# A four-layer graph-attention stack: another order for the last three attentions, and powers of row A moved forward

## The diff under test

Four things change. (1) In step 15 the scores of B15 (`gram`, with ScalarE's copies and VectorE's leaky) are made between the tiles of C13, not after them. (2) Step 16 is written out: the head of C14 is made among the transposes of B15, then B15 is weighed, then all of C14, and the head of C15 (transposes, values, highest) is made among the tiles of C14; before, half of C14 was weighed ahead of B15 and half behind it. (3) So that C14 and C15 can be in work together, C15 uses the buffers and PSUM places of attention A, which is done by then (`home`), and writes its quotients into an xB buffer (`quotients`); its first four tiles are summed together, step by step as each row of weights comes (`weigh_half`). (4) In every step, ScalarE's first half `row_power("A", i + 1, 0)` stands ahead of the second half of `normed("B", i)` and not behind it.

```
+            def home(x, b):
+                return "A" if x == "C" and b == B - 1 else x
+            def quotients(b):
+                return quo if b < B - 1 else xB[B % 2]
...
 # VectorE
+                    def middle_and_last():
+                        b = B - 1
+                        new, old = xC[b % 3], xB[b % 2]
+                        shares("C", b - 2, 3)
+                        highest_share("C", 2)
+                        lower(b, 0)
+                        columns("C", b - 1)
+                        lower(b, 1)
+                        exponents("C", b - 1)
+                        lower(b, 2)
+                        factors("C", b - 1)
+                        lower(b, 3)
+                        lower(b, 4)
+                        weights("C", b - 1, 0)
+                        weights("C", b - 1, 1)
+                        lower(b, 5)
+                        lower(b, 6)
...
+                        shares("C", b - 1, 2)
+                        columns("C", b)
+                        exponents("C", b)
+                        shares("C", b - 1, 3)
+                        highest_share("C", 2)
+                        factors("C", b)
+                    def last():
+                        b = B - 1
+                        for j in range(T):
+                            weights("C", b, j)
+                        shares("C", b, 0)
+                        shares("C", b, 1)
+                        elu_positive(b - 1)
+                        elu_negative(b - 1)
+                        shares("C", b, 2)
...
 # ScalarE
+                    def gram_beside_last(b):
+                        new = xC[(b - 1) % 3]
+                        high_scores(b)
+                        scaled("C", b - 2, 0)
+                        normed("C", b - 1, new, 0)
+                        scaled("C", b - 2, 1)
+                        normed("C", b - 1, new, 1)
+                        keep_scores(b, 0)
+                        keep_scores(b, 1)
+                        scaled("C", b - 2, 2)
+                        keep_scores(b, 2)
+                        score_exps(b, 0)
+                        for j in range(3, T):
+                            keep_scores(b, j)
+                        score_exps(b, 1)
+                        score_exps(b, 2)
+                    def middle_and_last():
+                        b = B - 1
+                        new = xC[b % 3]
+                        scaled("C", b - 2, 3)
+                        relu_hT("C", b - 1, "A", B)
+                        for j in range(3, T):
+                            score_exps(b, j)
+                        exps("C", b - 1)
+                        row_power("C", b - 1, 0)
+                        row_power("C", b - 1, 1)
...
                         if nextA:
                             exps("A", i + 1)
+                        if nextA and i != 0:
+                            row_power("A", i + 1, 0)
                         if AA:
                             normed("B", i, newB, 1)
                         if nextA and i != 0:
-                            row_power("A", i + 1, 0)
                             row_power("A", i + 1, 1)
...
 # TensorE
+                    def weigh_half(x, b):
+                        y = home(x, b)
+                        for m in range(PARTS // 2):
+                            take(free_q, m, S[x, "quo"], b * PARTS + m + 1)
+                        pe.wait_ge(S[x, "prod"], b + 1)
+                        for j in range(T):
+                            pe.wait_ge(S[x, "wts"], b * T + j + 1)
+                            for c in range(T // 2):
+                                last = nc.tensor.matmul(Q_SLOTS[c // 2][:, c % 2, 0:PW], wts[y][:, j, c * P:c * P + P], hP[y][:, j, :],
+                                                        start=(j == 0), stop=(j == T - 1))
+                                if j == T - 1:
+                                    last.then_inc(S[x, "tile"], 1)
+                    def gram_beside_last(b):
+                        turn_h("B", b, hV[b % 2], free_p, 0, "lo")
+                        for c in range(T):
+                            weigh("C", b - 2, c)
+                            for j in ((), (), (), (0,), (1,), (2, 3), (4, 5), (6, 7))[c]:
+                                gram(b, j)
+                    def middle_and_last():
+                        b = B - 1
+                        turn_h("C", b - 1, hN, free_q, 0, "hT")
+                        turn_rows(b, 0, 1)
+                        values("C", b - 1, free_q, 0, T)
+                        turn_rows(b, 1, 2)
+                        highest("C", b - 1, free_q, 1)
+                        turn_rows(b, 2, 3)
+                        rows("C", b - 1, free_q, 0)
+                        turn_rows(b, 3, 5)
+                        rows("C", b - 1, free_q, 1)
+                        turn_rows(b, 5, 7)
+                        for c in range(T):
+                            weigh("B", b, c)
+                        for c in range(T):
+                            weigh("C", b - 1, c)
+                            if c == 4:
+                                turn_h("C", b, hN, free_p, 1, "hT")
+                            if c == 5:
+                                values("C", b, free_p, 0, T)
+                            if c == 6:
+                                highest("C", b, free_p, 1)
+                        rows("C", b, free_p, 0)
+                        rows("C", b, free_p, 1)
                     def run(i):
+                        if i == B:
+                            return middle_and_last()
+                        if i == B + 1:
+                            weigh_half("C", B - 1)
+                            for c in range(T // 2, T):
+                                weigh("C", B - 1, c)
+                            return
...
-                        if i == B:
-                            for k0, k1 in GROUPS_T:
-                                turn_rows(i - 1, k0, k1)
-                            for c in range(T // 2):
-                                weigh("C", i - 2, c)
-                            for c in range(T):
-                                weigh("B", i - 1, c)
-                            for c in range(T // 2, T):
-                                weigh("C", i - 2, c)
-                            return
```

More of the change, by code:

```diff
@@ L899, in columns @@
                         dve.wait_ge(S[x, "wh_made"], b + 1)
+                        y = home(x, b)
                         for banks, places, tiles in GROUPS:
-                            nc.vector.tensor_copy(cols[x][:, tiles, :].rearrange("p (a t) k -> p a t k", a=banks.stop - banks.start),
-                                                  VALUES[x][:, banks, places, P:VW])
+                            nc.vector.tensor_copy(cols[y][:, tiles, :].rearrange("p (a t) k -> p a t k", a=banks.stop - banks.start),
+                                                  VALUES[y][:, banks, places, P:VW])
@@ L909, in exponents @@
                         dve.drain()
[L911 to L915, removed]
+                        nc.vector.tensor_scalar(us[y][:, :], cols[y][:, :, 1], top[:, 0:1], US_MAX, ALU.add, ALU.min).then_inc(S[x, "us"], 1)
@@ L917, in factors, with lowest @@
+                        nc.vector.tensor_scalar(te[y][:, :], cols[y][:, :, 0], top[:, 0:1], None, ALU.subtract).then_inc(S[x, "te"], 1)
+                    def lowest(x, b):
+                        nc.vector.tensor_tensor(rec_top[:, 3, :], rec_top[:, 3, :], least[home(x, b)][:, :], ALU.max)
                     def factors(x, b):
                         dve.wait_ge(S[x, "exp"], b + 1)
+                        y = home(x, b)
                         for banks, places, tiles in GROUPS:
                             a, t = banks.stop - banks.start, places.stop
-                            e = hP[x][:, tiles, P:PW].rearrange("p (a t) d -> p a t d", a=a)
@@ L922, in factors @@
-                            last = nc.vector.tensor_tensor(hP[x][:, tiles, 0:P].rearrange("p (a t) d -> p a t d", a=a),
-                                                           VALUES[x][:, banks, places, 0:P], e.to_broadcast([P, a, t, P]), ALU.mult)
+                            e = hP[y][:, tiles, P:PW].rearrange("p (a t) d -> p a t d", a=a)
+                            last = nc.vector.tensor_tensor(hP[y][:, tiles, 0:P].rearrange("p (a t) d -> p a t d", a=a),
+                                                           VALUES[y][:, banks, places, 0:P], e.to_broadcast([P, a, t, P]), ALU.mult)
@@ L933, in weights @@
                             dve.wait_ge(S[x, "s_row"], 2 * b + 2)
-                        nc.vector.scalar_tensor_tensor(wts[x][:, j, :], row_e[x][:, :], least[x][:, j:j + 1], ring[x][:, j % MR, :],
+                        y = home(x, b)
+                        nc.vector.scalar_tensor_tensor(wts[y][:, j, :], row_e[y][:, :], least[y][:, j:j + 1], ring[x][:, j % MR, :],
```

(126 more changed lines are left out.)

45 lines of the change are left out of this document (18 added, 27 removed).

## What the kernel has to compute

```
# x (16, 1024, 128) float32, adj (16, 1024, 1024) int32, in each layer h = relu(layernorm(x))
x = x + L0(h, adj)      # graph layer with batch norms over all 16 graphs: the stages before the change
# layer 1 ("A"): Wh = h W^T, s = Wh a_src, t = Wh a_dst
x = x + softmax(where(adj, leaky(s_i + t_j), -inf)) @ Wh
# layer 2 ("B"): scores from e_ij,k = sum_d h_id h_jd a_kd, picked by adj == k + 1
x = x + softmax(where(adj == 1, leaky(e_0), NEG)...) @ h
# layer 3 ("C"): as A with W_3, a_3, mask adj > 0, then elu
x = x + elu(softmax(where(adj > 0, leaky(s_i + t_j), NEG)) @ Wh)
```

## Baseline

| | us |
|---|---|
| median of the timed runs | 1567.9 |
| the profiled execution's own time | 1560.2 |
| its span | 1558.4 |
| TensorE busy | 1405.3 (90%) |
| VectorE busy | 1140.0 (73%) |
| ScalarE busy | 826.5 (53%) |
| GpSimd busy | 385.3 (25%) |

### One profiled run, no edit

The page is one execution under the profiler, slowest core; times in us unless marked ns, Lnnn a source line. Parts: engine busy times, 40 slices in busy tenths (PEclk is TensorE's granted clock), DMA queues, the critical chain, the costliest instruction groups (busy, mean ns, idle before and its releaser), DMA issues.

```text
span 1558.4 us, 33042 instructions
## 1 busy us (share of the span) xinstructions
PE 1405.3 (90%) x12740; PEld 1268.7 (81%) x12740; DVE 1140.0 (73%) x3270; ACT 826.5 (53%) x1825; POOL 385.3 (25%) x337
## 2 busy tenths in 40 slices
PE   5899998899845969999999999999999999999685
PEld 5899998555435859989999899998999999989585
DVE  4666664778643677888888888888888888887724
ACT  4687875122233464665656655557466565563521
POOL 6343430000000313313223133131331322313400
PEclk9999998899957989999999999999999999999896
DMA  9999991467811212133131231322314313122001
GB/s 207 226 212 211 218 207 62 146 232 252 286 37 48 82 41 78 39 102 94 44 95 52 86 103 35 102 79 65 89 37 107 89 48 96 28 69 69 28 14 42
DMA packets 109599, 161.95 MB, mean 104 GB/s; under 512 B 9472, under 2 KB 61312, under 8 KB 107392
## 3 DMA queue, kind: packets, MB, share of 16 engines
q1 hardware_dynamic: 85248, 117.86, 25.8%
q0 software_dynamic: 19584, 33.56, 11.7%
q10 hardware_dynamic: 4608, 8.39, 1.5%
HBM read 151.40 MB, written 41.94 MB: 124 GB/s over the span
## 4 chain that ended last, share of the span: by engine, by line
PE 54%; ACT 6%; DVE 6%; issue 3%; DVEq 1%; POOL 1%; DMA 0%; POOLq 0%; ACTq 0%
PE ps L1503 36%; PE ps L1463 4%; PE ps L1486 3%; ACT hV L1230 3%; PE ps L1438 3%; PE ps L1475 2%; PE ps L1477 2%; PE ps L1476 2%; PE ps L1447 2%; DVE wts_C L934 1%; DVE wts_A L934 1%; PE ps L1431 1%; ACT wts_B L1272 1%; ACT hN L1233 1%; ACT row_A L1256 1%
## 5 line engine op out<-in xcount | busy, mean ns | idle before, releaser
L854 POOL TENSOR_TENSOR wts_B<-wts_B,off 128x1024 f32<-128x1024 f32 (+7 forms) x128 | 179.0, 1422 | 340.3 <-PE ps L1486 340.3
L1503 PE MATMUL ps<-hP_C,wts_C 128*128 128x129 f32 x2048 | 244.5, 280 | 10.7 <-DVE wts_C L934 10.7
L1503 PE MATMUL ps<-hP_A,wts_A 128*128 128x129 f32 x2048 | 247.9, 276 | 3.1 <-DVE wts_A L934 3.1
L1503 PEld LDWEIGHTS ps<-hP_C,wts_C 128*128 128x128 f32 x2048 | 238.6, 195 | 14.4 <-DVE wts_C L934 11.8
L1503 PE MATMUL ps<-hV,wts_B 128*128 128x129 f32 x2048 | 242.9, 274 | 1.6 <-ACT xC L1290 1.6
L1503 PEld LDWEIGHTS ps<-hP_A,wts_A 128*128 128x128 f32 x2048 | 238.0, 192 | 4.1 <-DVE wts_A L934 4.0
L1503 PEld LDWEIGHTS ps<-hV,wts_B 128*128 128x128 f32 x2048 | 235.8, 191 | 1.8 <-ACT xC L1290 1.8
L934 DVE SCALAR_TENSOR_TENSOR wts_C<-row_C,least_C,ring_C 128x1024 f32<-128x1024 f32 x128 | 173.1, 1366 | 2.1 <-ACT row_C L1256 1.5
L934 DVE SCALAR_TENSOR_TENSOR wts_A<-row_A,least_A,ring_A 128x1024 f32<-128x1024 f32 x128 | 161.0, 1275 | 11.9 <-ACT row_A L1256 9.1
L294 ACT ACTIVATE maskT<-ps 128x1024 fp8e4<-128x1024 bf16 x128 | 131.2, 1025 | 58.6 <-PE ps L336 46.4
L348 PE MATMUL ps<-x,adj_b 128*128 128x129 f16 x896 | 121.7, 224 | 11.5 <-ACT whn L277 9.5
(11 more groups left out here) (227 smaller groups left out, 2712.4 us busy)
## 6 DMA issues: line engine op xcount, KB each, us to landing
adj_b<-in_adj POOLq DMA_DIRECT2D x120, 256.0 KB, 9.8
maskT_scratch<-maskT SPq DMA_DIRECT2D x16, 1024.0 KB, 6.8
ring_A<-maskT_scratch SPq DMA_DIRECT2D x64, 256.0 KB, 2.9
off<-maskT_scratch SPq DMA_DIRECT2D x32, 512.0 KB, 6.5
ring_C<-maskT_scratch SPq DMA_DIRECT2D x64, 256.0 KB, 3.2
xa<-in_x SPq DMA_DIRECT2D x16, 512.0 KB, 4.7
whT_scratch<-whT_s ACTq DMA_DIRECT2D x32, 256.0 KB, 6.4
whT_b<-whT_scratch SPq DMA_DIRECT2D x16, 512.0 KB, 4.8
```

Source lines behind the costliest of these rows:

```text
L854: pool.tensor_tensor(w, w, off_fp8[:, k, k * P:N], ALU.mult).then_inc(S["B", "up"], 1)
L1503: last = nc.tensor.matmul(Q_SLOTS[c // 2 % 2][:, c % 2, 0:PW], wts[x][:, j, c * P:c * P + P], src[:, j, :], start=(j == 0), stop=(j == T - 1))
```

## Timing with the edit

The kernel now needs 2.2% less time.

The kernel after took 1532.6 us as the median of four runs (1530.65 to 1534.19), against 1567.7 us before (1567.07 to 1568.98): 35.1 us less, a ratio of 0.9775 with a 95% interval of 0.9758 to 0.9791. The profiled execution of before had been a quick one, 7.5 us under its median, and at least a part of that lies ahead of the changed code: ScalarE's first power of row A began at 454.7 us there, and between 457.3 and 461.3 us in all seven later traces.

A forecast was written before the change was run, and what follows sets the result against it. TensorE was taken to bound the stage, nearly always busy until 1450 us, with holes only at the end. Savings of 16 us in the steps and 18 us at the end make 34 us: 1534 us, between 1522 and 1548.

The forecast's parts named there:

- the steps of the pipeline: In 14 steps TensorE's wait for ScalarE's first row power goes, 18 us if nothing replaces it; 16 us taken.
- the end: From the end of C13's tiles to the last tile: 98 us before, 80 us after, 18 fewer.
- waits that take its place: In the steps, new waits replacing the row power's: 18 us would go if none came, 16 taken.
- The terms of the end: The counted pieces from C13's tiles to the last tile, 80 us together against 98 us before.
- Scores beside C13: Scores of B15 made in between C13's tiles: 6 us more there.
- The head of step 16: Start of step 16, set by GpSimd's masking: 15 us of work, about 4 us of start and wait, 19 together.
- B15's remaining seven tiles: The rest of B15 in step 16: 13 us.
- C14 with C15's head: C14's tiles, 14.5 us, with 4 us for the head of C15 among them.
- the rows of C15: Row transposes and powers of C15, after C14's tiles: 3 us.
- from there to the end of the last tile: C15's eight weights on VectorE, 10.5 us, four tiles summed beside them, and four tiles behind them, 8 us.
- that GpSimd's masking sets the start of B15: At the start of step 16, GpSimd's masking, 15 us of work, was taken to set the pace.
- the other side: ScalarE and VectorE hold TensorE up beside C13 by 20 us and steps find another wait: 1568 us; slower 0.03.

## Review

### Why the prediction was right, and where a step of it was not

- **The time.** I had forecast 1534 us, with 16 us from the steps of the pipeline and 18 us from the end, and 1532.6 us were measured. The traces show 16.1 us from the steps and 16.5 us from the end (the way from the start of C13's tiles to the end of the last tile, 112.9 us before and 96.4 after), 32.6 us together. On one chip, the change to the steps alone took the kernel from 1569.5 to 1549.3 us and the new end alone to 1549.0 us; the two ratios multiply to 0.9766, and both parts together gave 0.9775, so the savings add up as forecast. In the timed runs the difference is 35.1 us and in the profiled executions 26.0 us. The one of before happened to reach the changed code at 454.7 us and the one of after at 461.3 us, with the same code up to there; these 6.6 us make up the way from 26.0 to 32.6. The other 2.5 us of the timed difference are not explained.
- **The main cause, first half: a power that TensorE waited for stood behind four normalisations that nobody waited for.** In each step TensorE fills one PSUM bank twice, and the second filling waits for ScalarE to have read the first. That wait was 1.35 us, 14.8 us in 11 steps, and with the power moved ahead it is 0. With this line moved alone the kernel took 1549.3 us against 1569.5 us, ratio 0.9886 (0.9855 to 0.9917), and the steps took 964.6 us for 980.5. I had put the wait at 18 us in 14 steps (1.35 us each make 18.9; the traces have 18.8, from 21.1 us in 16 waits to 2.3 in 2), and had allowed 2 us for waits that take its place. TensorE gained most of the wait: it was busy 778.4 of 800 us in this stretch before, the normalisations, now 0.5 us later, are read only some 10 us on, and only 1.2 us of new waits came in 11 steps.
- **The main cause, second half: all of C14's tiles now lie behind B15.** Before, TensorE waited 6.6 us among B15's transposes for VectorE's maskings, most of it (4.8 us) for one that stood behind two weights of C14, and another 5.1 us in C14's first tile for these weights, with all of B15's tiles behind it in TensorE's order. After B15 only four tiles were left to cover about 15 us of dependent work toward C15 (quotients, sum, statistics, normalisation, transposes, values), which left 4.6 us of waits that are gone now. Now B15 covers C14's weights and the eight tiles of C14 cover the way to C15, which is possible since C15 has the buffers of A. With half of C14 ahead of B15 again and C15's head behind C14, the end took 112.2 us, not 96.4, and the kernel 1548.3 us; 112.9 us was the end before. VectorE there made the maskings first and the weights after, and TensorE waited 9.0 us for the weights in C14's first tile in place of the 6.6 and 5.1. How much of this is the order and how much the place of C15's head, no run shows. That C15's first four tiles are summed as the weights come is worth 5.4 us of the end (101.8 us with one tile after another). For scores among C13's tiles the traces give 1.2 us (97.6 us with them behind), hardly more than the 0.5 and 0.9 us by which traces of the same end differ. These figures are not shares of a sum: each was taken out of the whole kernel after, and they add up to more than the 16.5 us.
- **Not all of the end's saving is waiting.** For the same 652 matmul records TensorE was idle 23.7 us before and 13.1 after, and busy 89.2 and 83.3 us, at a mean granted clock of 0.85 and 0.93. With half of C14 ahead of B15 again, both came back: 23.8 us idle and 88.4 us busy at 0.88. So about 6 of the 16.5 us are the same matmuls done in less time at a higher granted clock.
- **The terms of the end.** I had put 98 us before and 80 us after, from the end of C13's tiles before; the traces give 97.7 and 81.2. Scores beside C13 cost 8.8 us of TensorE's way and not 6: TensorE was busy 21.5 of the 24.0 us there, the rest went into small waits. The head of step 16 up to the end of B15's first tile took about 17 us and not 19, B15's remaining seven tiles 15.3 us with the low clock in them (I had 13, and 2 for the clock), C14 with C15's head 17.4 (18.5), the rows of C15 2.7 (3), and from there to the end of the last tile 19.8 (18.5). The misses cancel.
- **The step that missed: that GpSimd's masking sets the start of B15.** For the head of step 16, from C13's last tile to B15's first, I had taken GpSimd's 15 us of before as they stood and 4 us of start and waits with them. After, the same eight maskings took 10.4 us and were done at 1464.8 us, and TensorE waited until 1466.38 us for VectorE's masking, which stood behind two weights of C14. With those two maskings ahead of the weights the wait of 2.65 us was gone. That saved no idle time, since TensorE then waited 2.25 us before B15's fifth tile (13.0 us idle in the end for 13.1), and the end, 95.1 us for 96.4, was shorter by matmuls that took 82.1 us for 83.3, in a single trace. The size of this term, 19 us for about 17, came out nearly right for a wrong reason.
- **Against the other side.** I had named TensorE held up by scores beside C13 as the way to no gain. TensorE was idle 2.5 us beside C13 and 6.9 us in the head of step 16, and the two stretches took 2.8 us more and about 2 us less than forecast. With the scores behind C13's tiles the end was no shorter (97.6 us for 96.4).

### What to carry to other kernels

In a stage where one engine is busy 97% of the time, look for its short wait that comes once in every step, and for what the engine that ends it did just before: here four instructions that were needed 10 us later, and one line moved took 1.1% off. At the end of a pipeline put whole independent work between a result and its successor, so that it covers both the making of its own inputs and the way to the next stage, and give the last item buffers that have fallen free so that it can. While inputs still come one by one, sum several outputs at once with each of them, so that fewer are left when the last input is there.

### What the runs showed of the hardware

**VectorE and GpSimd take longer beside each other.** The weight of C, 1.27 us in the median, took up to 2.79 us before and 2.16 us after; the longest lie where GpSimd masks. Two rows of VectorE in the kernel after, beside GpSimd's row:

```profile
1457.61 0.60 DVE L921 TENSOR_SCALAR us_C<-cols_C,top 128x8 f32<-128x8 f32 x1
1458.13 1.60 DVE L922 TENSOR_SCALAR te_C<-cols_C,top 128x8 f32<-128x8 f32 x1
...
1456.41 8.41 POOL L862 TENSOR_TENSOR wts_B<-wts_B,off 128x896 f32<-128x896 f32 x7 [2.71 <-PE ps L1580]
```

The second is an operation on 8 columns whose median is 0.224 us over its 15 executions on C. GpSimd's eight maskings of B15 took 15.05 us before, with weights and maskings of VectorE beside them, where those of the other fifteen graphs took 10.9 us each on average (179.0 us for all sixteen); they took 10.42 us after, with VectorE busy 12.46 of 16.70 us. The Trainium skill, page "SBUF — State Buffer", section "Who interferes with whom", says that VectorE's second pair of SBUF ports is also GpSimd's, that an operation of VectorE with two inputs in SBUF contends with a GpSimd instruction that reads SBUF, and that one in a two-port mode holds the pair to its end or is blocked. The rows agree in that both engines lengthen and that even a tiny operation does; no run here took GpSimd's work away to show it alone.

**The granted clock of four tiles summed at once.** In the 10.30 us in which TensorE summed four tiles with each weight it counts as busy all the time, yet the mean granted clock was 0.71, between its two levels of 1.2 and 2.4 GHz; in the 4.10 us before it had been busy 1.21 us only. It cost little, since the four tiles ended 1.2 us behind the last weight. The Trainium skill, page "TensorE: Matmul & The Clock Gate", section "What's actually happening", says that the low level is the default and activity releases the high one; the trace agrees, with 1.00 granted in the four tiles that follow.

**The first 460 us wander.** The unchanged part ahead of the first power of row A took between 454.7 and 461.3 us over eight traces, 6.6 us, more than several effects measured here. What makes it wander stays open.
